# A graph network's aggregation pass: eight slots of gathered rows, and finished nodes handled once per eight groups

**Trace summary.** How to read it: one execution, slowest core, us unless ns; L and a number is a source line. 1 busy time by engine, 2 the same in 40 slices (tenths; PEclk the granted TensorE clock), 3 DMA queues, 4 the chain that set the end, 5 groups by cost and what they waited for, 6 DMA issues and landing times. The chain is left out here.

```text
span 7976.7 us, 168547 instructions
## 1 busy us (share of the span) xinstructions
PE 6681.2 (84%) x53406; PEld 5425.9 (68%) x53407; DVE 4413.7 (55%) x5989; ACT 2285.6 (29%) x3783; POOL 5616.9 (70%) x5903
## 2 busy tenths in 40 slices
PE   6999999788887888976888888788768888888886
PEld 4777776688886887875656666666656666666664
DVE  7888885322223222235656656566566666666666
ACT  6888885000000000002222222222322222222223
POOL 5666663677776777766777777777477777777774
PEclk9999999888888888887988989898888889899897
DMA  6666665677777777863222222222222222222222
GB/s 212 244 249 248 246 250 172 249 277 268 285 273 268 273 277 267 296 216 107 71 70 68 69 72 68 68 73 68 83 64 73 68 66 75 66 75 68 65 74 71
DMA packets 409730, 1226.49 MB, mean 154 GB/s; under 512 B 119675, under 2 KB 212947, under 8 KB 360990
## 3 DMA queue, kind: packets, MB, share of 16 engines
q1 hardware_dynamic: 207943, 741.50, 26.0%
q0 software_dynamic: 188528, 235.73, 14.1%
q10 hardware_dynamic: 13160, 248.08, 7.8%
HBM read 943.27 MB, written 281.57 MB: 154 GB/s over the span
## 5 line engine op out<-in xcount | busy, mean ns | idle before, releaser
L2118 POOL DMA_INDIRECT data<-q_rows,idx x3328 | 3162.9, 950 | 1119.8 <-issue 994.0
L984 POOL DMA_INDIRECT data<-h_parts,idx x2508 | 2408.6, 960 | 1058.9 <-issue 905.7
L1120 PE MATMUL p_z<-hs,adj 128*128 128x192 bf16 x22442 | 2122.0, 253 | 71.5 <-issue 65.6
L1120 PEld LDWEIGHTS p_z<-hs,adj 128*128 128x128 bf16 x22442 | 1949.7, 100 | 328.4 <-issue 133.8
L2257 ACT COPY back<-p_back 128x1024 f32<-128x1024 f32 x418 | 423.0, 1012 | 2378.4 <-PE p_back L2144 2378.4
L2328 DVE TENSOR_TENSOR_SCAN run<-reset,run,p_turn 128x1024 f32<-128x1024 bf16 x416 | 974.1, 2342 | 143.2 <-PE p_turn L2191 140.2
L1277 ACT CAST adj<-p_count 128x1012 bf16<-128x1012 f32 x836 | 919.4, 1100 | 147.6 <-PE p_count L1106 124.7
L580 DVE TENSOR_TENSOR hot<-p_ramp,ends 128x2048 f32<-128x2048 f32 x416 | 949.7, 2283 | 0.2
L2150 PE MATMUL part<-hot,t 128*128 128x128 f32 x6688 | 906.4, 294 | 45.2 <-issue 45.2
L2150 PEld LDWEIGHTS part<-hot,t 128*128 128x128 f32 x6688 | 876.2, 212 | 45.8 <-issue 45.8
L2144 PEld LDWEIGHTS p_back<-ident,run 128*128 128x128 f32 x3344 | 426.6, 157 | 572.0 <-issue 571.9
(11 more groups left out here) (363 smaller groups left out, 6152.1 us busy)
## 6 DMA issues: line engine op xcount, KB each, us to landing
adj<-counted SPq DMA_DIRECT2D x304, 1568.0 KB
counted<-adj ACTq DMA_DIRECT2D x76, 3136.0 KB
reset<-flags SPq DMA_DIRECT2D x208, 512.0 KB
data<-q_rows,idx POOLq DMA_INDIRECT x3328
data<-h_parts,idx POOLq DMA_INDIRECT x2508
feat<-in_ea_blocks SPq DMA_DIRECT2D x208, 128.0 KB
ea<-in_ea_cols SPq DMA_DIRECT2D x154, 88.0 KB
rden<-node_rows SPq DMA_DIRECT2D x50, 256.0 KB
```

The costliest lines, as they stand in the source:

```text
L984: pool.indirect_dma_start(out=data[:, p % HELD, j, 0:PARTS], out_offset=None, in_=table[:, :], in_offset=bass.IndirectOffsetOnAxis(ap=idx[ ...
L1120: mm = pe.matmul(p_z[:, 0:PARTS], adj[:, (q + LAG) % 2, hi, :], hs[:, hi, :], start=(hi == 0), stop=(hi == BLOCKS - 1))
L2118: pool.indirect_dma_start(out=data[:, r, j, :], out_offset=None, in_=q_rows[:, :], in_offset=bass.IndirectOffsetOnAxis(ap=idx[:, r, j:j + ...
```

**Starting point.**

- time, median of 3 runs: 7979.01 us (7977.65 to 7987.79)
- profiled execution: its time, its span: 7978.42 us, 7976.7 us
- TensorE matmul busy: 6681.2 us, 84%
- TensorE weight load busy: 5425.9 us, 68%
- GpSimd busy: 5616.9 us, 70%
- VectorE busy: 4413.7 us, 55%
- ScalarE busy: 2285.6 us, 29%
- gathers of the aggregation (L2118): 3328, 3162.9 us busy, mean 950 ns; idle before them 1119.8 us
- gathers of the convolutions (L984): 2508, 2408.6 us busy, mean 960 ns; idle before them 1058.9 us

**Task.**

```python
def _pna_layer(x, src, dst, edge_attr, We, be, Wp, bp, Wo, bo, Wl, bl, g, b):
    n = x.shape[0]
    e = edge_attr @ We.T + be
    m = jnp.concatenate([x[dst], x[src], e], axis=-1) @ Wp.T + bp
    ones = jnp.ones((m.shape[0],), x.dtype)
    cnt = jax.ops.segment_sum(ones, dst, n)
    ssum = jax.ops.segment_sum(m, dst, n)
    denom = jnp.maximum(cnt, 1.0)[:, None]
    mean = ssum / denom
    mean_sq = jax.ops.segment_sum(m * m, dst, n) / denom
    std = jnp.sqrt(jnp.maximum(mean_sq - mean * mean, 0.0) + EPS_STD)
    mn = jax.ops.segment_min(m, dst, n)
    mx = jax.ops.segment_max(m, dst, n)
    ...
    agg = jnp.concatenate([mean, mn, mx, std, ssum], axis=-1)
    deg = jnp.maximum(cnt, 1.0)[:, None]
    amp = jnp.log(deg + 1.0) / AVG_DEG_LOG
    att = AVG_DEG_LOG / jnp.log(deg + 1.0)
    out = jnp.concatenate([agg, agg * amp, agg * att], axis=-1)
    out = jnp.concatenate([x, out], axis=-1) @ Wo.T + bo
    out = out @ Wl.T + bl
    mu = out.mean(axis=0)
    var = out.var(axis=0)
    out = (out - mu) / jnp.sqrt(var + EPS_BN) * g + b
    return jax.nn.relu(out)
```

**Patch.**

`SLOTS` goes from 4 to 8: `data` and `idx` get eight slots, GpSimd may run eight groups ahead, and a turn of the loop is eight groups (26 turns instead of 52). The tiles that TensorE, ScalarE and SyncE fill or read per group (`feat`, `t3`, `reset`) stay at four slots (`HELD_T`). Finished quads are looked up once per eight groups; in the unrolled last turn they are not looked up, and a new function `nodes_left` runs the quads of the last two turns after the last group. SyncE asks for node loads in the middle of a turn. `dynamic_dma_scratch_size`, the bytes of each SBUF partition reserved for descriptors of GpSimd's DMAs, is set to 8192, where the default, 16384, held before. The table of finished quads, made once in the preparation, has an entry per turn of `SLOTS` groups and shrinks with it.

```diff
--- before.py
+++ after.py
@@ -26,7 +26,8 @@
 P = 128
 G = 8
 GE = G * P
-SLOTS = 4
+SLOTS = 8
+HELD_T = 4
 NG = -(-E // (GE * SLOTS)) * SLOTS
 EP = NG * GE
 CH = 512
@@ -1992,9 +1993,9 @@
         sb, ps, sem = chip.scope(ctx)
         idx = sb("idx", [P, SLOTS, G], I32)
         data = sb("data", [P, SLOTS, G, D])
-        feat = sb("feat", [G * FE, SLOTS, P])
-        t3 = sb("t3", [P, SLOTS, G, 3, D])
-        reset = sb("reset", [P, SLOTS, GE], BF16)
+        feat = sb("feat", [G * FE, HELD_T, P])
+        t3 = sb("t3", [P, HELD_T, G, 3, D])
+        reset = sb("reset", [P, HELD_T, GE], BF16)
         run = sb("run", [P, 2, GE])
         back = sb("back", [P, G, P])
         hot = sb("hot", [P, 2, 2, G, P])
@@ -2057,6 +2058,12 @@
 
             finished_quads(eng, quads_of(eng, chip.nodes, k - 1), body, ready)
 
+        def nodes_left(eng, body, ready=None):
+
+            low, _ = quads_of(eng, chip.nodes, last_k - 1)
+            _, high = quads_of(eng, chip.nodes, TURNS - 1)
+            finished_quads(eng, (low, high), body, ready)
+
         at_nodes = lambda n, width: bass.ds(n * CH, width)
 
         def turns(eng, body):
@@ -2071,14 +2078,14 @@
         def _(sp):
             def load(k, two, fresh):
 
-                r, g = 2 * two, k * SLOTS + 2 * two
+                r, g = 2 * two % HELD_T, k * SLOTS + 2 * two
                 if not fresh:
-                    sp.wait_ge(s_feat, g - (SLOTS - 2))
+                    sp.wait_ge(s_feat, g - (HELD_T - 2))
                     gate(sp)
                 sp.dma_start(feat[:, r:r + 2, :], ea_blocks[bass.ds(g * P, 2 * P), :].rearrange("(c p) f -> p c f", p=P))\
                   .then_inc(s_edge[two], 16)
                 if not fresh:
-                    sp.wait_ge(s_run, g - (SLOTS - 3))
+                    sp.wait_ge(s_run, g - (HELD_T - 3))
                     gate(sp)
                 sp.dma_start(reset[:, r:r + 2, :].rearrange("p c e -> p (c e)"),
                              flags[bass.ds(g * GE, 2 * GE)].rearrange("(a e) -> a e", a=1).broadcast_to([P, 2 * GE]))\
@@ -2097,11 +2104,12 @@
                 sp.dma_start(scales[high, :], spread(amp_row, n, D)).then_inc(s_loads, 16)
 
             for two in range(SLOTS // 2):
-                load(0, two, True)
+                load(0, two, 2 * two < HELD_T)
             with sp.Fori(1, TURNS) as k:
                 for two in range(SLOTS // 2):
                     load(k, two, False)
-                nodes(sp, k, load_nodes)
+                    if 2 * two + 2 == HELD_T:
+                        nodes(sp, k, load_nodes)
             nodes(sp, TURNS, load_nodes)
             load_nodes(QUADS - 1)
 
@@ -2133,7 +2141,7 @@
                 pe.wait_ge(s_edge[r // 2], k * 16 + 16)
                 pe.wait_ge(s_t, g + SLOTS - 1)
                 gate(pe)
-                pe.matmul(p_feat[:, r % 2, :], feat[:, r, :], w.edge[:, :, :].rearrange("p j f -> p (j f)"),
+                pe.matmul(p_feat[:, r % 2, :], feat[:, r % HELD_T, :], w.edge[:, :, :].rearrange("p j f -> p (j f)"),
                           start=True, stop=True).then_inc(s_feat, 1)
 
             def turn_back(e, par):
@@ -2147,7 +2155,7 @@
 
             def sums(x, slot, par):
                 for j in range(G):
-                    pe.matmul(part[:, x, 0, :], t3[:, slot, j, 1:3, :].rearrange("p b f -> p (b f)"),
+                    pe.matmul(part[:, x, 0, :], t3[:, slot % HELD_T, j, 1:3, :].rearrange("p b f -> p (b f)"),
                               hot[:, par, 0, j, :], start=(j == 0), stop=(j == G - 1))
 
             def maxima(x, par):
@@ -2189,7 +2197,7 @@
                     gate(pe)
                     for j in range(G):
                         m = pe.transpose(p_turn[:, j * P:(j + 1) * P],
-                                         t3[:, r, j, 0:2, :].rearrange("p b f -> p (b f)"), chip.ident[:, :])
+                                         t3[:, r % HELD_T, j, 0:2, :].rearrange("p b f -> p (b f)"), chip.ident[:, :])
                     m.then_inc(s_turn, 1)
 
                 sum_stage(i, (r + SLOTS - 1) % SLOTS, turn)
@@ -2229,7 +2237,7 @@
 
             def turn_of_four(k, r, has_next):
                 body(k, r, has_next)
-                if r == 0:
+                if r == 0 and not isinstance(k, int):
                     nodes(pe, k, of_nodes, lambda: scanned(k))
 
             pe.wait_ge(s_ready, 1)
@@ -2237,16 +2245,16 @@
             turns(pe, turn_of_four)
             sum_stage(NG, SLOTS - 1)
             pe.wait_ge(s_ones, 2)
-            nodes(pe, TURNS, of_nodes)
+            nodes_left(pe, of_nodes)
             of_nodes(QUADS - 1, END * P)
 
         @block.scalar
         def _(act):
             def split(g, r):
                 act.wait_ge(s_t, g + 1 + SLOTS)
-                t = t3[:, r, :, 1, :]
-                nc.scalar.mul(t3[:, r, :, 0, :], t, -1.0)
-                nc.scalar.activation(t3[:, r, :, 2, :], t, ACT.Square).then_inc(s_split, 1)
+                t = t3[:, r % HELD_T, :, 1, :]
+                nc.scalar.mul(t3[:, r % HELD_T, :, 0, :], t, -1.0)
+                nc.scalar.activation(t3[:, r % HELD_T, :, 2, :], t, ACT.Square).then_inc(s_split, 1)
 
             def indices(g, r):
                 nc.scalar.copy(idx[:, r, :], chip.src[:, g * G:(g + 1) * G] if isinstance(g, int)
@@ -2283,7 +2291,7 @@
             act.wait_ge(s_ones, 2)
             turns(act, body)
             copy_back(NG)
-            nodes(act, TURNS, of_nodes)
+            nodes_left(act, of_nodes)
             of_nodes(QUADS - 1, END * P)
 
         @block.vector
@@ -2292,7 +2300,7 @@
                 g = k * SLOTS + r
                 v.wait_ge(s_row[r], k * 16 * G + 16 * G)
                 v.wait_ge(s_feat, g + 1)
-                v.tensor_tensor(t3[:, r, :, 1, :], data[:, r, :, :],
+                v.tensor_tensor(t3[:, r % HELD_T, :, 1, :], data[:, r, :, :],
                                 p_feat[:, r % 2, :].rearrange("p (j f) -> p j f", j=G), ALU.add).then_inc(s_t, 1)
 
             def add(base, n, x):
@@ -2325,10 +2333,10 @@
                 v.wait_ge(s_turn, i + 1)
                 v.wait_ge(s_reset[r // 2], k * 16 + 16)
                 v.wait_ge(s_run, i + 1)
-                v.tensor_tensor_scan(run[:, r % 2, :], reset[:, r, :], p_turn[:, :],
+                v.tensor_tensor_scan(run[:, r % 2, :], reset[:, r % HELD_T, :], p_turn[:, :],
                                      run[:, (r + 1) % 2, GE - 1:GE], ALU.add, ALU.max).then_inc(s_run, 1)
                 finish(i, (r + 1) % 2)
-                if r == 0:
+                if r == 0 and not isinstance(k, int):
                     nodes(v, k, of_nodes, lambda: added(k))
 
             def added(k):
@@ -2365,7 +2373,7 @@
             v.memset(eps[:, :], EPS_STD).then_inc(s_ones, 1)
             for n, (s, count) in enumerate(((s_t, SLOTS), (s_bcopy, 1), (s_added_x, 1), (s_nodes, 1), (s_loads, 16))):
                 v.memset(scratch[:, n:n + 1], 0.0).then_inc(s, count)
-            v.memset(t3[:, SLOTS - 1], 0.0)
+            v.memset(t3[:, HELD_T - 1], 0.0)
             v.memset(hot[:, 1], 0.0).then_inc(s_hot, 1)
             v.memset(scratch[:, 7:8], 0.0).then_inc(s_ready, 1)
             v.memset(run[:, 1, :], 0.0).then_inc(s_run, 1)
@@ -2374,7 +2382,7 @@
             v.wait_ge(s_ramp, 1)
             turns(v, body)
             finish(NG, 1)
-            nodes(v, TURNS, of_nodes, lambda: added(TURNS))
+            nodes_left(v, of_nodes, lambda: added(TURNS))
             added(TURNS)
             of_nodes(QUADS - 1, END * P)
 
@@ -2693,7 +2701,7 @@
     from concourse import mybir as _mybir
     from concourse.bass_utils import run_bass_kernel_spmd as _run
 
-    nc = _bacc.Bacc("TRN2", target_bir_lowering=False, num_devices=1)
+    nc = _bacc.Bacc("TRN2", target_bir_lowering=False, num_devices=1, dynamic_dma_scratch_size=8192)
     x = _np.asarray(inputs["x"])
     ea = _np.asarray(inputs["edge_attr_16"])
     src = _np.asarray(inputs["src"])
```

**Predicted.** GpSimd was taken to bound the aggregation, its 3,328 gathers at 1.25 us unchanged. Pass ends +58 and scratch +9 to +15 made +69, about 8046 us; predicted 8044 us, range 8012 to 8072, slower 85%.

**Outcome.** New time over old: 1.0089, so slower.

| | before | changed |
|---|---|---|
| time, median | 7982.32 us (8 runs) | 8055.46 us (8047.52 to 8057.15, 7 runs) |
| profiled execution, span | 7976.7 us | 8046.6 us |

The ratio to before is 1.0089, 95% interval 1.0078 to 1.0101: 73 us slower. Of later executions of the changed kernel one took 15196.85 us, nearly twice the others; it stands in no median here, and what slowed it is not known.

What follows compares the result with a forecast made beforehand.

Steps and rivals of the forecast that it cites:

- GpSimd bounds the passes, and slots do not help: Both aggregation passes: GpSimd issues one gather per 1.25 us, none waiting for a free slot, so eight slots remove no wait.
- What a quad costs behind the last group: End of each pass: two full quads left behind the last group, 21 us each with landing, +42 a pass.
- What the freer last turn gives back: Last turn of each pass: with no quad run there, the last add to acc comes earlier, -13 us a pass.
- The descriptor scratch: Gathers in aggregation and convolution passes: long ones mark scratch wraps; half the scratch doubles them, 0.25 us each, +9 to +15.
- the ends: Behind the last gathers of both passes: -13 and +42 make +29 us a pass, +58 for both.

**Why the prediction was right.**

The forecast was 8044 us, slower, in a range of 8012 to 8072; measured were 8055.46 us, +73 us. Its total held, and one of its terms did not. The terms summed to +67 to +73; on the median before, 7979.01 us, its +69 makes 8048, and no reason was given for naming 8044.

**Main cause.** Finished nodes are handled in quads, while the gathers of the next groups go on. After the change the last look-up for them stands near the start of the turn before last, and none stands in the last eight groups of a pass, so two full quads (512 nodes each) besides the partial one run behind the last gather, where nothing covers them. The two stretches from the last gather of each pass onward grew by 33.4 and 30.8 us, 64.2 of the 69.9 us between the profiled spans. With the look-up put back in the last turn, which leaves one full quad, those stretches fell by 41.6 us and the kernel took 8001.75 us. With the new end alone on the old kernel, which leaves one full quad too, it took 8006.15 us. With eight slots and look-ups after every fourth group, which leaves no full one, it took 0.9999 of before (0.9990 to 1.0008).

**GpSimd bounds the passes, and slots do not help: right.** The forecast kept one gather per 1.25 us, with no wait for a slot to remove. GpSimd issued 320 gathers in 400 us before and after, one per 1.25 us, and no wait for a free slot of more than 0.3 us shows in either kernel. In the first set of runs the gather chain of a pass was 2087.4 to 2088.4 us in three profiles with four slots and 2085.4 to 2087.1 us in two with eight: some 2 us a pass at most.

**What a quad costs behind the last group: right.** The forecast took 21 us for each, from a quad before (5700.44 to the issue of the last load at 5718.71) and an estimate for landing. Measured from one quad's first VectorE instruction (`moments`) to the next one's: 22.1 and 20.4 us in the first pass, 19.8 and 20.2 in the second. Some 6 to 7 us of each is the wait between one quad's result and the next one's start (in the first pass from 5756.42 plus 0.74 to 5764.52, 7.4 us, and from 5777.95 plus 0.74 to 5784.91, 6.2 us), because the loads have one set of buffers and are issued when the quad before is done. The Trainium skill (DMA: Bandwidth & Descriptors, Latency and other measured facts) gives some 2 us as the fixed cost of a DMA. Here the last of the six loads, of 128 KB, was issued at 5761.44 and VectorE started at 5764.52, 3.1 us later; this is more than the fixed cost, and the transfer itself lies in it. The rest of the wait is the issue of six loads in turn, 5757.53 to 5761.91. The cycles vary with TensorE's granted clock: the last full quad took 13.2 us from `moments` to its result at a clock of 1.00 of full speed and 17.6 us at 0.70, in the two passes of the kernel with the look-up put back.

**What the freer last turn gives back: right in sign, a quarter too large.** The forecast moved the last add 13 us earlier. From the last gather to the last add it was 32.6 us before and 22.8 after, so 9.8 us (second pass: 33.3 and 23.6, 9.7 us). The last `t` (gathered rows plus edge part, VectorE's first work on a group) followed the start of the last gather by 4.75 us, where the forecast allowed 2, and the last add followed that `t` by 18.0 us instead of 17.0. Two small terms were not in the sum: the first quad started 3.0 instead of 2.0 us after the last add, and the partial one took 10.2 instead of 8.9 us. So the first pass got +35 us up to the last quad's result (-9.8, +42.5, +2.3), not +29.

**The descriptor scratch: wrong.** The forecast read the gathers of 1.2 instead of 0.94 us, two of which stood 96 apart, as the wrap of the scratch, and added 9 to 15 us for twice as many. With half the scratch alone on the old kernel the time was 7983.59 us, 1.0000 of before (0.9991 to 1.0009), and gathers over 1.1 us went from 85 to 67 (in the aggregation passes from 32 to 37, where double would be 64). The Trainium skill (SBUF — State Buffer, SBUF size: 192, 224, or 256?) calls this area the ring buffer of descriptors of GpSimd's DMAs, 16 KiB of each partition. Half of it cost nothing here. The distance of 96 was read as a period, and is three turns of the loop of 32 gathers: in the kernel before all 32 long gathers of the aggregation are number 2 or 23 to 25 of the 32 gathers in a turn, with half the scratch number 1 to 4 or 23 to 25. They go with the loop and not with the scratch; what lengthens them there is open.

So the total came near in part by luck: the ends were estimated at +58 and were +64.2, and the scratch's +9 to +15 was not there; it stood in for some 12 us whose place is open.

**What stays open.** Ends and gather chains make +61 us, and the medians differ by 73 (interval 62 to 81) in the first set of runs and by 70 (55 to 85) in the second. In the profiled execution 8.9 us lie ahead of the first aggregation. The same stretch was 2.9 us longer than before with the look-up put back, in which all code and sizes ahead of the aggregation are those of the change, and 7.2 us longer in the old kernel with the new end alone, where they are those of before. So some of it comes and goes without the change, and the remainder (12 us in the first set; 4.5 us between the changed kernel and the one with look-ups after every fourth group) is not tied to a part of the change.

**What to carry to other kernels.**

A loop over more steps at a time also coarsens everything that is done once per turn, and the last turn's share of that work has no later turn to hide under: count what is left behind the last unit of the bound engine before and after. Look whether the engine that fills the slots is seen waiting for one before adding more; here it never was, the engine that empties them waited for rows, and four more slots bought at most 2 us a pass. A chain of pieces left for the end pays the issue and landing of each one's loads, 6 to 7 us of some 21 here. Issuing those loads ahead, into a second set of buffers, could save up to that much per piece; this was not tried.

**What the runs showed of the hardware.**

- Half the descriptor scratch, 8192 bytes of each partition instead of 16384, changed nothing measurable in a kernel with 5,836 gathers, those of the aggregation issued one per 1.25 us: 1.0000 of before (0.9991 to 1.0009).
- The last gather of a pass lands late: 4.75 us from its start to the `t` that waited for it alone (4.1 and 4.4 us in two other kernels), where the `t` of the group before followed its last gather (5706.63) by 2.6 us. I have no experiment on why.
- What a quad costs goes with the granted clock of TensorE. The windows below are from `moments` to the result of the full quad behind the last add, in the first and the second pass of the kernel with the look-up put back (columns as in the windows above). The work is the same 18 matmuls; they took 9.16 us at a granted clock of 1.00 (2.4 GHz throughout) and 13.70 us at 0.70 (part of the time at 1.2 GHz), and the quad 13.20 and 17.63 us.

```profile
5734.13:5747.33 13.20, 9.16 (x18) 2.33 (x18) 5.28 (x8) 1.81 (x3) 0.00 (x0) 1.00 0.00 0
7907.85:7925.48 17.63, 13.70 (x18) 3.23 (x18) 5.28 (x8) 1.81 (x3) 0.00 (x0) 0.70 0.00 0
```

- With the loop over eight groups more instructions are fetched: instruction packets of queue 14 went from 53 (0.43 MB) to 324 (2.65 MB), and with look-ups per four groups to 351, a kernel that takes the time of before. The two instruction queues of the changed kernel (packets, MB, share of the DMA engines' time):

```profile
q14 instruction: 324, 2.65, 0.1%
q8 instruction: 57, 0.93, 0.0%
```
